# Three small TensorE operations of the first write run over more array rows

**Profiler page.** The page is one execution under the profiler, slowest core; times in us unless marked ns, Lnnn a source line. Parts: engine busy times, 40 slices in busy tenths (PEclk is TensorE's granted clock), DMA queues, the critical chain, the costliest instruction groups (busy, mean ns, idle before and its releaser), DMA issues.

```text
span 2231.4 us, 34733 instructions
## 1 busy us (share of the span) xinstructions
PE 2104.9 (94%) x11176; PEld 1715.9 (77%) x11176; DVE 1501.6 (67%) x1982; ACT 1086.5 (49%) x1700; POOL 1166.5 (52%) x717
## 2 busy tenths in 40 slices
PE   6988889999997999799999999999889999999999
PEld 4777766666665888688888898999668877888887
DVE  6687766777776889445655437677867666756663
ACT  3444447888894788632322336665633222223231
POOL 0111127899896877400000058776657676675473
PEclk9999997999998999799999999999999999999999
DMA  5678763334323766467898748788989699897796
GB/s 189 208 233 256 232 193 105 99 99 107 98 72 103 277 228 232 151 212 256 297 327 283 244 154 300 301 298 289 333 319 302 218 315 312 276 304 257 258 328 200
DMA packets 259628, 516.93 MB, mean 232 GB/s; under 512 B 20978, under 2 KB 136690, under 8 KB 240964
## 3 DMA queue, kind: packets, MB, share of 16 engines
q1 hardware_dynamic: 259524, 515.60, 69.4%
HBM read 359.81 MB, written 155.45 MB: 231 GB/s over the span
## 4 chain that ended last, share of the span: by engine, by line
PE 55%; DMA 10%; DVE 9%; POOL 9%; issue 8%; ACT 6%; SPq 1%; ACTq 0%; POOLq 0%; DVEq 0%
PE s_m_psG L2358 8%; PE s_m_psU L2358 8%; POOL s_a_pl L1068 7%; PE s_psF L2954 6%; PE s_psF L2956 6%; PE s_psF L2955 6%; PE s_w_psA L1922 5%; PE s_w_psB L1922 5%; DMA s_q_xc<-xP 4%; DMA s_f_xs<-xnT 2%; DVE s_w_ab L1690 1%; PE s_w_psT L1954 1%; PE s_w_psB L1373 1%; POOL s_f_xs L2910 1%; PE s_psO L923 1%
## 5 line engine op out<-in xcount | busy, mean ns | idle before, releaser
L1068 POOL TENSOR_TENSOR s_a_pl<-s_a_pf,s_a_ph 128x1024 fp32r<-128x1024 f32 (+1 forms) x128 | 279.8, 2217 | 39.1 <-ACT s_a_pf L1024 38.9
L2910 POOL TENSOR_TENSOR s_f_xs<-s_f_xl,s_f_xs 128x1024 f32<-128x1024 f32 x80 | 208.8, 2610 | 144.7 <-DMA s_f_xs<-xnT 144.6
L2094 POOL TENSOR_TENSOR s_w_yl<-s_w_y,s_w_yh 128x1024 fp32r<-128x1024 f32 x32 | 76.1, 2399 | 365.9 <-ACT s_w_yh L2002 365.9
L951 DVE TENSOR_REDUCE s_a_mx<-s_psS 128x1 f32<-128x896 f32 (+2 forms) x248 | 179.2, 754 | 78.3 <-PE s_psS L874 78.3
L2783 ACT ACTIVATE s_f_xh<-s_f_xs 128x1024 fp32r<-128x1024 f32 x80 | 84.9, 1061 | 292.5 <-POOL s_f_xs L2910 292.5
L2834 DVE TENSOR_TENSOR s_f_xl<-s_f_xs,s_f_xh 128x1024 fp32r<-128x1024 f32 x80 | 105.2, 1315 | 161.4 <-ACT s_f_xh L2783 161.4
L2954 PE MATMUL s_psF<-s_f_wh,s_f_xh 128*128 128x512 f32 x448 | 177.0, 395 | 9.4 <-DVE s_f_acc L2851 8.3
L448 POOL TENSOR_TENSOR s_q_qk<-s_q_ra,s_q_rb 128x1024 f32<-128x1024 f32 x16 | 37.7, 2358 | 279.5 <-DVE s_q_rb L691 279.5
L2956 PE MATMUL s_psF<-s_f_wh,s_f_xl 128*128 128x512 f32 x448 | 176.3, 393 | 0.0
L2955 PE MATMUL s_psF<-s_f_wl,s_f_xh 128*128 128x512 f32 x448 | 176.2, 393 | 0.0
L1021 ACT ACTIVATE s_a_ph<-s_psX 128x1024 fp32r<-128x1024 f32 (+1 forms) x160 | 150.3, 939 | 49.7 <-PE s_psX L903 43.9
(11 more groups left out here) (332 smaller groups left out, 6382.2 us busy)
## 6 DMA issues: line engine op xcount, KB each, us to landing
s_f_xl<-xnT SPq DMA_DIRECT2D x112, 512.0 KB, 5.6
s_f_xs<-xnT SPq DMA_DIRECT2D x80, 512.0 KB, 7.0
s_q_xt<-xT SPq DMA_DIRECT2D x16, 1024.0 KB, 7.5
s_q_xc<-xP SPq DMA_DIRECT2D x16, 1024.0 KB, 10.1
hsD<-s_q_hs SPq DMA_DIRECT2D x16, 1024.0 KB, 4.8
s_w_hin<-hsD SPq DMA_DIRECT2D x16, 1024.0 KB, 5.0
hs<-s_w_res SPq DMA_DIRECT2D x16, 1024.0 KB, 3.8
s_m_raw<-giT SPq DMA_DIRECT2D x32, 512.0 KB, 5.4
```

The lines of the kernel that those rows point to most:

```text
L951: dve.tensor_reduce(mx[:, slot % 2, qi:qi + 1], psS[:, off:off + (qi + 1) * P], AX, ALU.max).then_inc(mx_ok, 1)
L1068: pool.tensor_tensor(pl[:, r, cols], pf[:, j - 1, 0:n], ph[:, r, cols], ALU.subtract).then_inc(pl_ok, 1)
L2910: pool.tensor_tensor(xs[i % 3][:], xl[u % 4][:].bitcast(F32), xs[i % 3][:], ALU.add if product(u)[1][1][2] > 0 else ALU.subtract).then_inc ...
```

**Starting point.**

| what | before |
|---|---|
| median of three runs | 2226.97 us (2223.96 to 2235.63) |
| profiled execution, its own time | 2233.45 us |
| its span | 2231.4 us |
| mean granted TensorE clock | 0.972 |
| PE busy in the span | 2104.9 us, 94% |
| chain that ended last: PE, DMA, DVE, POOL, issue, ACT | 55%, 10%, 9%, 9%, 8%, 6% |
| first write, 692 to 906 us: PE busy | 198.83 of 214.00 us |
| first write: DVE, ACT, POOL busy | 178.33, 157.03, 162.13 us |
| first write: mean granted clock | 0.94 |
| granted clock from 745 to 851 us | 1.00 |

**Computes.**

```python
def rat_write(res, y, wod_w, wab_w, wab_b, du_w, du_b):   # H=512, C=4, RH=16, DR=8
    o_d = y @ wod_w.T
    A_B = y @ wab_w.T + wab_b
    out, delta_low = o_d[..., :H], o_d[..., H:]            # delta_low has 8 columns
    A_logit, B_proj, B_skip = split(A_B, [48, 96])
    delta = jax.nn.softplus(delta_low @ du_w.T + du_b)     # 8 -> 512, plus a bias
    A_neg = -jax.nn.softplus(A_logit)
    A_bar = jnp.exp(delta * A_neg)
    B_bar = (A_bar - 1.0) / (A_neg - SSM_EPS) * B_proj
    ...
    return (hs * A_full + out * B_full).reshape(b, l, H * C)
```

**Modification.** The 9 small columns are transposed together with the 119 columns of `pa` behind them, so that the transpose is 128x128 and `dlT` has 128 rows; `du` is filled up with 119 rows of zeros, and the delta product contracts over 128 rows instead of 9. The matrix `pick` gets 48 zero rows under its 16, and `rr` holds its 16 rows four times, loaded by four DMAs instead of one, so that the spreading contracts over 64 rows instead of 16. What is computed is the same.

```diff
-        du = sb("w_du", [S0, H])
+        du = sb("w_du", [P, H])
-        pick = sb("w_pick", [NH, KH, P])
+        pick = sb("w_pick", [4 * NH, KH, P])
...
-        rr = sb("w_rr", [NH, B, L])
+        rr = sb("w_rr", [4 * NH, B, L])
...
-        dlT = sb("w_dlT", [S0, P])
+        dlT = sb("w_dlT", [P, P])
...
-        psL = psT[1][0:S0, 0:P]
+        psL = psT[1][:, 0:P]
...
             act.activation(pick[:].rearrange("h g (n d) -> h (g n) d", d=HD),
-                           spread(k["ident"][0:NH, 0:NH].unsqueeze(2), NH, NH, HD), ACT.Copy).then_inc(ready, 1)
+                           spread(k["ident"][0:4 * NH, 0:NH].unsqueeze(2), 4 * NH, NH, HD), ACT.Copy).then_inc(ready, 1)
...
             sp.wait_ge(rec_out, 16 * (b + 1))
-            sp.dma_start(rr[:, b], io["oR"][b * NH:(b + 1) * NH]).then_inc(rr_in, 16)
+            for j in range(4):
+                sp.dma_start(rr[j * NH:(j + 1) * NH, b], io["oR"][b * NH:(b + 1) * NH]).then_inc(rr_in, 16)
...
-                pe.transpose(psL, pa[:, q, 0:S0], k["ident"][:]).then_inc(dl_mm, 1)
+                pe.transpose(psL, pa[:, q, 0:P], k["ident"][:]).then_inc(dl_mm, 1)
...
-            pe.wait_ge(rr_in, 16)
+            pe.wait_ge(rr_in, 64)
...
-                    pe.wait_ge(rr_in, 32)
+                    pe.wait_ge(rr_in, 128)
...
-        "du1": np.concatenate([a["adub"][None], a["aduw"].T], 0),
+        "du1": np.concatenate([a["adub"][None], a["aduw"].T, np.zeros((P - DR - 1, H), np.float32)], 0),
```

**After the run.** About level: a run takes 0.38% less time than it did.

The changed kernel took 2217.97 us in the median of 22 runs (2205.63 to 2225.65), the kernel before 2227.03 us in 22 runs beside it (2210.31 to 2235.63). The ratio is 0.9962, 95% interval 0.9947 to 0.9977: 0.38% faster, a small gain that is clear of the scatter. The scatter itself shrank: 12 of the 22 runs before lie above 2226 us, none of the 22 after does.

The account below looks back on a forecast made before the run. The prediction took the first write to be bound by a loop through several engines, about 13.4 us a tile. 2.4 us gained against 0.5 us lost made 2 us gained; it predicted 2224.5 us, range 2215 to 2232.

Parts of the forecast that it names:

- another way: TensorE's clock in the first write: padding keeps the upper level, saving 5 to 10 us, near 2218 us; chance a fifth.
- the main sum: First write: 2.4 us gained over 16 tiles, against 0.5 us more before the first spreading; 2 us gained, 0.1%.
- what bounds the stage: First write: a loop of TensorE, ScalarE and VectorE, about 13.4 us a tile; small transpose and spreading on it, delta product not.
- the gain per tile: Spreading with 64 rows gives back up to 0.20 us, small transpose 0 to 0.1 more or less; 0.15 us taken, 16 tiles.
- the price of four transfers: First spreading, already waiting 1.56 us for the inverse sums, which now come by four transfers: 0.5 us more.

**Why the time came inside the range by another way than the main sum.**

**The main cause.** The change makes no tile shorter. It makes TensorE's clock fall to its lower level (1.2 GHz) less often: the mean granted clock of a run rose from 0.973 (35 runs of the kernel before, taken beside the experiments, as the clocks of the 22 beside the change are not on record) to 0.980 (22 runs after), and the mean time of the 22 runs against 22 beside them fell from 2225.5 to 2217.2 us. One fall in a steady tile costs 4.2 us: a tile of 13.64 us becomes one of 17.81, mostly because the 32 products of the read take 7.09 us instead of 3.79. In two traces of the kernel before there are three such falls in steady tiles or the last full step, all beginning in the delta product, behind the spreading. The trace of the changed kernel shows none; but single traces of three variants without a gain (everything moved and few rows read, only the small transpose padded, everything padded to 32) show none either. So what carries the cause is the clock over many runs. That clock is a mean over the whole kernel: that the falls which went lay in the first write is argued, from where all changed operations and those three falls lie, and was not counted over many traces.

With all transfers and sizes of the change, but only the 9 and 16 rows read, the mean clock was 0.972 and the mean time 2226.0 us, as before. With the delta product and small transpose padded it was 0.978 and 2219.0 us; with the transpose alone 0.973 and 2225.9 us. With everything padded to 32 it was 0.975 and 2225.4 us (these last two beside a kernel before of 0.974 and 2222.4 us). So the rows of the delta product make most of the gain, at 128 and not at 32; the spreading at 64 rows adds a smaller part, which its own run (clock 0.976, 4.1 us with a standard error of 2.3) suggests and does not prove.

**Right: what bounds the stage.** The prediction put the stage in a loop through several engines of about 13.4 us a tile, with the delta product beside it, so that a shorter delta product would only lengthen TensorE's wait for ScalarE. The undisturbed tile stayed at 13.64 us to the hundredth, in the kernel before (801.89 - 788.25) and after (794.61 - 780.97), in turn with tiles of 13.35. The delta product and the read behind it took 0.19 us less of TensorE's time, and the two waits for ScalarE grew from 0.24 and 0.44 us to 0.44 and 0.64.

**Wrong: the gain per tile.** The sum took 0.15 us a tile, 2.4 us in all, on the ground that eight spreading passes cost 0.135 us each and full transposes 0.11 each, and that the difference was the price of few rows. It was not: with 64 rows the eight passes still take 1.08 us, with 32 rows their group in the timeline lasts 1.15 us, as with 16, and the small transpose stays at 0.11. The step that failed compared two different operations, the eight passes of a product against eight transposes, and put their difference down to the one property that was to change. The term is zero. A small gain did appear, off the loop: the delta product's group and the read behind it were followed by the next one at 1.05 and 3.62 us before (793.00, 794.05, 797.67) and at 0.97 and 3.51 us after (785.70, 786.67, 790.18), 0.19 us a tile, and it ended in the wait. That the sum pointed to a faster time, as the result did, was luck: neither of its terms was seen.

**Wrong: the price of four transfers.** The 0.5 us for the first spreading is not seen. That spreading waited 1.56 us for its inverse sums in the one trace before and not at all in the changed kernel's trace, nor in a second trace of the kernel before. With all four transfers, but few rows read, it waited 1.50 us:

```profile
684.65 1.12 PE L1384 MATMUL s_w_psA<-s_w_rr,s_w_pick 16*128 16x128 f32 x8 [1.50 <-DMA s_w_rr<-oR]
```

So the wait comes and goes with one transfer and with four, and no price of the four is seen.

**Right in kind, too low in weight: the clock.** The prediction named as its other way that few active rows might count as little activity and that padding would then save two or three dips, 5 to 10 us, near 2218 us. The runs show this in effect: a higher clock with more rows read, 8.3 us in the mean, 9.1 between the medians, 2217.97 us. How many dips a run saves was not counted. But this way had a chance of one in five, and the central 2224.5 us left it out. The evidence at hand was one window, 890 to 895 us, with the clock at 0.50 and TensorE busy for all 5.00 us. That the lower level came while the engine was busy and after a piece of work with few rows should have weighed more. A second clue was the scatter of three runs over 11.7 us, nearly three falls of 4.2 us.

The Trainium skill, page "TensorE: Matmul & The Clock Gate", section "What's actually happening", says that the lower level is the default and that activity releases the engine from it. The runs agree in so far as the clock followed what the engine was given to do: 0.980 in the mean with the rows padded, 0.972 with the same transfers and few rows read.

**Why less came back than the clock suggests.** Among the 35 runs of the kernel before a run with 0.001 more clock was 2.0 us faster, so 0.007 would be worth 14 us, and 8.3 came. One could look for the rest in the filling of the pipeline, where other engines bind. In the changed kernel's trace TensorE waits 3.06 us for ScalarE in one of those steps:

```profile
726.01 0.63 PE L1371 MATMUL s_w_psB<-s_w_brow,s_w_c 128*128 128x320 f32 x1 [3.06 <-ACT s_w_hT L1479]
```

But the second trace of the kernel before has nearly the same wait in the same step:

```profile
727.29 0.63 PE L1370 MATMUL s_w_psB<-s_w_brow,s_w_c 128*128 128x320 f32 x1 [2.79 <-ACT s_w_hT L1478]
```

So this wait does not explain the difference.

The runs themselves say more. At a clock of 0.980 or more, five runs of the kernel before had a mean of 2210.3 us and fifteen of the changed one 2215.4 us. Set against the straight line of time over clock through those 35 runs, which is itself uncertain by about 1 us at 0.980, the changed kernel lies 6.4 us higher in the mean. With the delta product and small transpose padded it is 4.0 us, with everything padded to 32 rows 3.6, and with the spreading padded 1.8 (standard errors of 0.6 to 1.1 us). With everything moved and few rows read it is -0.7 us and with the transpose alone 0.3. So at equal clock the kernels whose products read more rows are slower, as if the padding had a price of some 6 us, of which the clock gives back more. No trace here shows where: the steady tiles are equal in all eight. What it is stays open.

**What to carry to other kernels.**

Short products with few contraction rows can go with falls of TensorE's clock, though the engine shows as busy. Padding them with zero rows raised the mean clock from 0.973 to 0.980 here and cost no time in a steady tile, though at equal clock the padded kernel as a whole was some 6 us slower; the balance was 8.3 us of 2225.5. Look for it by the granted clock in windows of a few microseconds and by the clock and scatter of many runs, not by durations or by one pair of traces. Before calling a difference between two operations the price of a property, find rows that differ in that property alone.

**What the runs showed of the hardware.**

- The rows of a product did not change its duration here: the eight passes of the spreading take 1.08 us with 16 and with 64 rows, and the two passes of the delta product have a group of 1.12 us with 9 and with 32 rows and of 1.13 us with 128.
- The rows did change the clock: mean granted clock 0.973 with 9 and 16 rows (35 runs), 0.980 with 128 and 64 (22 runs). With 32 rows it was 0.975 (12 runs), not clear of the 0.974 of the kernel before beside it.
- The clock fell while TensorE showed as busy: from 890 to 895 us it was busy for 5.00 us of 5.00 at a clock of 0.50. One fall in a steady tile cost 4.2 us.
- With few rows the falls are a matter of chance from run to run: the same kernel took 2206.81 to 2238.11 us in the runs beside the experiments, at a clock of 0.968 to 0.981.
- The wider small transpose, 128 columns instead of 9, did not help the clock: 0.973 over 12 runs, 0.974 of the kernel before beside it.
